# Value products ahead of the maximum's products in an attention loop on TensorE

## The diff under test

In each unit, the six value products of unit u - 2 are issued right after the score products, and the two products for the maximum of unit u + 11 after them. Before, the two came first. The other engines' programs and all waits are the same.

```diff
             for u in range(UNITS):
                 qk(u)
+                if u >= 2:
+                    av(u - 2)
                 m = u + LEAD
                 if m < UNITS:
                     pe.wait_ge(S("max_read"), m)
                     max_unit(m, MB)
-                if u >= 2:
-                    av(u - 2)
                 bank_work(u)
             av(UNITS - 2)
             av(UNITS - 1)
```

## The program it belongs to

```python
q = xn @ Wq                                   # xn, cn: layer norms of x and of the context
k, v = split(cn @ Wkv, 2)                     # 16 heads of 64, one null key and value ahead
sim = einsum('bhid,bhjd->bhij', q * scale, k) # 128 queries x 2049 keys, per batch entry and head
attn = softmax(where(mask, sim, max_neg))
out = einsum('bhij,bhjd->bhid', attn, v) @ Wo
x = x + layernorm(out)
```

## Where the time went without the edit

| what | value |
|---|---|
| time, median of 3 runs | 538.66 us (537.89 to 539.1) |
| the profiled execution's own time | 538.43 us |
| its span in the trace | 536.4 us, mean granted clock 0.938 |
| TensorE (PE) busy | 476.9 us, 89% of the span |
| VectorE (DVE) busy | 408.3 us, 76% |
| ScalarE (ACT) busy | 334.9 us, 62% |
| GpSimd (POOL) busy | 212.9 us, 40% |
| maximum, L774 | 128 times, mean 1218 ns |
| subtraction, L880 | 128 times, mean 1223 ns |
| additions of head outputs, L807 | 60 times, mean 349 ns |
| chain that ended last | PE 81%, DVE 7%, issue 4%, ACT 4% |

### One profiled run, no edit

One profiled execution on the slowest core, in us unless ns is written; L12 is line 12 of the kernel. 1 busy time (PEld: TensorE's weight loads), 2 busy tenths in 40 slices (PEclk: granted clock), 3 DMA queues, 4 the chain that ended last, 5 costly groups with the idle time before them and its releaser, 6 DMA issues.

```text
span 536.4 us, 7260 instructions
## 1 busy us (share of the span) xinstructions
PE 476.9 (89%) x2732; PEld 251.3 (47%) x2732; DVE 408.3 (76%) x601; ACT 334.9 (62%) x449; POOL 212.9 (40%) x213
## 2 busy tenths in 40 slices
PE   4386699899999999999999999999999999995445
PEld 4363244344454545454545454545454545453233
DVE  3869488988888889897888888878888888454432
ACT  2323477566667676777676767786767677862532
POOL 1499999999200073652571315010103150103110
PEclk9678799999999999999999999999999999999565
DMA  8940000060015121712030000000000000000000
GB/s 248 298 85 0 1 1 1 2 77 2 0 10 70 12 69 11 149 14 66 0 79 1 1 1 0 2 0 1 0 2 1 1 0 2 1 0 2 1 0 21
DMA packets 44138, 16.54 MB, mean 31 GB/s; under 512 B 35095, under 2 KB 40008, under 8 KB 44104
## 3 DMA queue, kind: packets, MB, share of 16 engines
q1 hardware_dynamic: 42104, 13.73, 14.6%
q10 hardware_dynamic: 2000, 2.36, 1.4%
HBM read 11.58 MB, written 0.26 MB: 22 GB/s over the span
## 4 chain that ended last, share of the span: by engine, by line
PE 81%; DVE 7%; issue 4%; ACT 4%; DMA 2%; POOL 1%; SPq 0%; POOLq 0%; ACTq 0%; DVEq 0%
PE ps L985 79%; DVE mx L774 2%; DMA mrow<-in_mask 1%; DVE y L807 1%; DMA qh<-mall 1%; ACT pp L623 1%; ACT ps L619 1%; DVE pp L880 1%; ACT cx L645 1%; DVE mall L781 1%; DVE cx L914 0%; ACT cx L640 0%; PE ps L1141 0%; PE ps L994 0%; SPq L266 0%
## 5 line engine op out<-in xcount | busy, mean ns | idle before, releaser
L880 DVE TENSOR_TENSOR pp<-ps,pp 128x1024 f16<-128x1024 f32 x128 | 156.5, 1223 | 56.3 <-ACT pp L623 55.2
L619 ACT ACTIVATE ps<-ps 128x1024 f32<-128x1024 f32 x128 | 129.0, 1008 | 111.1 <-PE ps L985 110.8
L774 DVE TENSOR_REDUCE mx<-ps 128x1 f32<-128x1024 f32 x128 | 155.5, 1218 | 21.9 <-PE ps L985 18.7
L985 PE MATMUL ps<-pp,ch 128*128 128x512 f16 x512 | 152.2, 379 | 0.8 <-DVE pp L880 0.8
L623 ACT ACTIVATE pp<-ps 128x1024 f16<-128x1024 f32 x128 | 131.1, 1024 | 11.6
L985 PE MATMUL ps<-qh,cTh 128*128 128x512 f16 x256 | 76.7, 382 | 8.1 <-DMA qh<-mall 5.5
L985 PE MATMUL ps<-cTh,qh 128*128 128x512 f16 x256 | 76.4, 382 | 8.2 <-DVE mx L774 7.1
L985 PEld LDWEIGHTS ps<-pp,ch 128*128 128x128 f16 x512 | 50.0, 98 | 61.3 <-DVE pp L880 1.3
L985 PE MATMUL ps<-ql,cTh 128*128 128x512 f16 x256 | 76.6, 381 | 0.0
L985 PE MATMUL ps<-qh,cTl 128*128 128x512 f16 x256 | 76.6, 381 | 0.0
L985 PE MATMUL ps<-pp,cl 128*128 128x512 f16 x256 | 76.1, 379 | 0.0
(11 more groups left out here) (223 smaller groups left out, 538.1 us busy)
## 6 DMA issues: line engine op xcount, KB each, us to landing
late<-in_w SPq DMA_DIRECT2D x2, 1024.0 KB, 7.0
early<-in_Wkv ACTq DMA_DIRECT2D x2, 512.0 KB, 8.1
cx<-in_ctx SPq DMA_DIRECT2D x4, 256.0 KB, 11.3
qh<-mall SPq DMA_DIRECT2D x64, 0.2 KB, 5.0
den<-osum SPq DMA_DIRECT2D x60, 0.5 KB, 2.0
early<-in_Wq ACTq DMA_DIRECT2D x1, 512.0 KB, 5.5
early<-in_Wo ACTq DMA_DIRECT2D x1, 512.0 KB, 11.9
rowb<-in_spread SPq DMA_DIRECT2D x1, 388.0 KB, 7.1
```

Source lines behind the costliest of these rows:

```text
L619: A.activation(s2, s2, ACT.Exp).then_inc(S("exp"), 1)
L774: V.tensor_reduce(mx[:, m // 2, m % 2:m % 2 + 1], src, op=ALU.max, axis=AX_X, negate=True).then_inc(S("max_read"), 1)
L880: V.tensor_tensor(pp[:, SLOTS + u % SLOTS, :], SC[u % 2], pp[:, u % SLOTS, :], ALU.subtract).then_inc(S("pl_ready"), 1)
L985: return T.matmul(o, a, b_, start=start, stop=stop, **k)
```

## Timing with the edit

Change in run time: +0.22%.

The kernel with the value products ahead took 539.97 us (median of 11 runs, 538.25 to 540.78); the kernel before, in as many runs, 538.54 us. The ratio is 1.0022 with a 95% interval of 1.0012 to 1.0033: slower by 0.2%, about 1.4 us.

What follows compares the result with a forecast made beforehand. The prediction took TensorE to set the pace, with time coming only from stalls that vanish or appear. 2 x 0.43 = 0.86 us saved and 0.5 us lost gave 0.4 us net: 538.3 us, range 536.9 to 541.2.

Steps and rivals of the forecast that it cites:

- the sum: Whole kernel: 0.86 us saved, 0.5 us lost, 0.4 us net, no measurable change, 538.3 us.
- The plain unit: Main loop: the subtraction ends at 226.74, TensorE wants it at 227.11; about 0.4 us of margin stays, no stall.
- The maximum starts 1.29 us later: VectorE's maximum in a unit starts later by six products, 6/14 of 3.02 us = 1.29 us.
- The units with four output additions: Units with L807 use nearly all the margin; 0 to 0.2 us lost in some groups, 0.5 us in all.
- Two waits of 1.08 us for a maximum: TensorE's waits in the main loop vanish; about 0.65 us of each returns as subtraction wait, 0.86 us saved.
- The two waits for a subtraction ahead of them: TensorE's waits of 1.42 and 0.18 us, before the two for a maximum, were to stay.

## Afterwards

### Why the prediction was wrong

The forecast was no measurable change: 0.86 us saved and 0.5 us lost, 0.4 us less in the sum. The kernel became 1.4 us slower (539.97 against 538.54 us, ratio 1.0022).

**Main cause: VectorE now frees the shared bank `TB` later, and TensorE, which sets the pace, waits for it in five of the 128 units of the loop: 3 x 0.25 + 2 x 0.62 = 1.99 us.** `TB` takes the results of the small stages between the units, and TensorE may write it only when VectorE has read what is in it. In two units the last readers are the additions of the head outputs; they ended 0.43 us before TensorE's weight load for the output projection, end 1.10 us later in the unit now, and the unit is 0.62 us longer. In three units the last reader is the bias addition of the projection for the small causal attention; it had 0.46 us to spare, ends 0.71 us later, and the unit is 0.25 us longer.

With the old order put back in just the five units ahead of these handovers the kernel took 538.61 us, and all five losses were gone. With the new order kept and only the handovers eased (the bias added earlier, the output projection issued one set of score products later) they were gone too, at 538.33 us. Issuing only the output projection later took away the two losses of 0.62 us and left the three of 0.25 us: 538.58 us. In these last two runs another 0.38 us went that the change had not cost: a wait for `TB` at the last output projection of the loop, which the kernel before had as well.

Point by point:

- *The plain unit keeps about 0.4 us of margin and does not stall.* Right: 0.46 us, and TensorE is busy for 50.00 of 50 us in most stretches.
- *The maximum starts 1.29 us later.* Right, to the hundredth.
- *The units with four output additions lose 0 to 0.2 us each, 0.5 us in all, in their wait for the subtraction.* Not seen in the changed kernel. A loss of 0.12 to 0.18 us shows in three units once the handover two units ahead no longer stalls, 0.47 us in all with the handovers eased. These are the groups in which VectorE makes the bias addition besides; the other groups show no such loss.
- *Two waits of 1.08 us for a maximum, at 107 and 135 us, vanish and about 0.65 us of each returns.* Right in kind: the gap to the unit behind each is 0.61 us shorter (forecast 0.43), and 0.48 us stands there as a wait for the next subtraction.
- *The two waits for a subtraction ahead of them, at 104 and 132 us, stay.* Half wrong. They follow a tiny VectorE instruction that ends only when a GpSimd instruction does. GpSimd keeps its own time, so TensorE, which came about 0.6 us earlier to the second, waited 0.81 us there in place of 0.18. The second pair of waits gave back what it won (+0.64 and -0.61 us), and the saving was 0.81 us in all, from the first pair (-0.23 and -0.61 us). That this lies so near the forecast 0.86 us is luck: it is one pair's gain and not two.
- *The step that failed: the sum asked only for TensorE's waits on the maximum and on the subtraction, and put all other waits at nothing.* VectorE does other work behind the delayed maximum, in the same program order, and three kinds of it release something that TensorE needs: the bias addition and the output additions release `TB`, and the last step of a group's maximum starts the transfer of rows that the next group's score products need. The margins at `TB` were in the trace before, 0.43 and 0.46 us to TensorE's weight loads, smaller than the delay, and I did not read them. They cost 1.99 us, where the sum had 0.5 us for another wait.
- The rest of the 1.43 us by which the loop grew is 0.23 us in the first group. There the last step of the maximum was done 1.5 us later; 2.40 us in which its four row transfers were issued and 5.0 us (the median) from issue to landing fit the moment at which the unit that needs them starts (83.53 us). This was read from the trace only, and no run took it apart.

The amount of the delay decides. With two of the six products ahead, 0.43 us of delay, no handover lost anything and the kernel took 537.88 us (0.9986, 0.9977 to 0.9994). With four ahead, 0.86 us, the output projections lost 0.19 us each and it took 538.21 us. With all six they lose 0.62 us each. And where the hold behind GpSimd was removed by moving that tiny instruction, the addition of an offset to four columns, to ScalarE, the old order took 533.85 us and the new one 536.19 us: the order could win only where another cause had stalled the engines.

### What to carry to other kernels

When work is reordered on the engine that sets the pace, list every release that the delayed engine gives it, shared banks of the small stages included, and compare each margin with the delay; the plain unit alone says little. Take the margin up to the first instruction that waits, here the weight load and not the product. A partial move that stays below the smallest margin can take the gain without the price. And before mending a stall with order, find what holds the instruction ahead of it: here one 0.17 us addition, held for 3.44 and 2.20 us in the loop, cost the loop 4.45 us (424.10 us, and 419.65 us with the addition on ScalarE). Written as four single columns on VectorE it gave 532.31 us for the whole kernel, part of it ahead of the loop.

### What the runs showed of the hardware that was not expected

- A VectorE `tensor_scalar` of 128x4 from SBUF to SBUF was held for 2.20 to 3.44 us, until the running GpSimd instruction of two inputs ended (to within 0.03 us), and so was a `scalar_tensor_tensor` with two SBUF inputs (3.06 us). A `tensor_reduce` of 0.17 us right ahead of it, and a subtraction of 1.23 us with one input in PSUM, ran beside GpSimd unhindered.
- Four `tensor_scalar` of one column took 0.34 us together beside the same GpSimd instruction that held the one of four columns for 2.96 us (one place, one profile of each).
- A late release cost TensorE more than the idle time of its products shows: 0.35 us idle at the output projection, but 0.62 us from unit to unit. The weight load ahead of the product waited 0.84 us and started 3.53 us after the unit's first product, where it was 2.81 us: 0.72 us later.
